# An edge stage of 33 gathered and 16 multiplied tiles: two phases turned into sixteen equal periods

**Profiler page.** The page is one execution under the profiler, slowest core; times in us unless marked ns, Lnnn a source line. Parts: engine busy times, 40 slices in busy tenths (PEclk is TensorE's granted clock), DMA queues, the critical chain, the costliest instruction groups (busy, mean ns, idle before and its releaser), DMA issues. The chain is left out here.

```text
span 1803.7 us, 34156 instructions
## 1 busy us (share of the span) xinstructions
PE 1503.5 (83%) x9917; PEld 1215.4 (67%) x9917; DVE 841.5 (47%) x2104; ACT 571.9 (32%) x1579; POOL 983.1 (55%) x979
## 2 busy tenths in 40 slices
PE   2796988888885999999999777543999999999774
PEld 2663554544454888877778665433999999999563
DVE  5685443444445656655555388750222222222365
ACT  1693222222222333323232044440333333333331
POOL 4365777777777778777777336452333333332000
PEclk8798999999997999999999888756999999999887
DMA  9666666666665554555545545436756578674353
GB/s 312 215 215 185 176 177 168 177 175 176 173 169 143 139 136 132 136 141 136 136 134 146 153 133 159 153 94 178 254 162 226 193 253 271 211 254 141 123 184 121
DMA packets 179792, 313.67 MB, mean 174 GB/s; under 512 B 24039, under 2 KB 119658, under 8 KB 179329
## 3 DMA queue, kind: packets, MB, share of 16 engines
q0 software_dynamic: 51872, 162.28, 32.0%
q1 hardware_dynamic: 125472, 148.21, 25.7%
q10 hardware_dynamic: 2400, 2.62, 0.5%
HBM read 315.57 MB, written 60.78 MB: 209 GB/s over the span
## 5 line engine op out<-in xcount | busy, mean ns | idle before, releaser
L735 POOL DMA_INDIRECT got<-table,idx x627 | 670.7, 1070 | 209.1 <-issue 149.6
L841 PE MATMUL bank<-got,onehot 128*128 128x264 bf16 x1881 | 292.1, 279 | 61.9 <-DMA got<-table,idx 60.3
L890 PE MATMUL bank<-region,kvz 128*128 128x264 bf16 x2352 | 305.9, 276 | 0.0
L841 PEld LDWEIGHTS bank<-got,onehot 128*128 128x128 bf16 x1881 | 173.4, 98 | 147.0 <-DMA got<-table,idx 89.9
L1921 POOL DMA_INDIRECT moe_d<-region,goal x114 | 111.8, 981 | 291.7 <-DVE region L1901 288.3
L890 PEld LDWEIGHTS bank<-region,kvz 128*128 128x128 bf16 x2352 | 226.5, 98 | 28.4
L1876 ACT ACTIVATE region<-bank,b1T 128x128 f32<-128x128 f32 x456 | 130.0, 368 | 336.0 <-PE bank L1832 336.0
L768 ACT CAST kvz<-bank 128x392 bf16<-128x392 f32 x256 | 124.3, 486 | 283.2 <-PE bank L879 282.4
L1901 DVE TENSOR_TENSOR region<-bank,b_bc 128x256 f32<-128x256 f32 x114 | 48.3, 424 | 328.3 <-PE bank L1842 328.3
L850 PE MATMUL bank<-kvz,region 128*128 128x512 f32 x392 | 185.3, 618 | 6.7 <-DVEq L966 6.4
L1545 POOL DMA_INDIRECT slots_x<-region,slot x98 | 98.2, 1002 | 112.3 <-ACT region L1506 69.1
(11 more groups left out here) (291 smaller groups left out, 2069.0 us busy)
## 6 DMA issues: line engine op xcount, KB each, us to landing
region<-in_L_ffn_w SPq DMA_DIRECT2D x116, 512.0 KB
kvz<-in_L_ffn_w SPq DMA_DIRECT2D x112, 512.0 KB
region<-slots_x SPq DMA_DIRECT2D x114, 128.5 KB, 3.6
region<-xnT_d SPq DMA_DIRECT2D x98, 128.0 KB, 2.4
got<-table,idx POOLq DMA_INDIRECT x627, 3.3
region<-moe_d SPq DMA_DIRECT2D x5, 1792.0 KB, 9.9
table<-region SPq DMA_DIRECT2D x6, 1386.0 KB, 5.5
xnT_d<-xnT SPq DMA_DIRECT2D x49, 128.0 KB, 2.3
```

Source lines behind the costliest of these rows:

```text
L735: pool.indirect_dma_start(got[:, i, :, :].rearrange("p q c -> p (q c)"), None, table, bass.IndirectOffsetOnAxis(ap=idx[:, u, i:i + 1], axis=0)
L841: m = pe.matmul(bank[u][:, 0:ROW], onehot[:, i, :], got[:, i, q, :], start=i == 0 and q == 0, stop=i == SLICES - 1 and q == PARTS - 1)
L890: m = pe.matmul(bank[4 + u][:, 0:ROW], pair_counts[u][:, t, :], parts[:, t, q, :], start=t == 0 and q == 0, stop=t == TILES - 1 and q == P ...
```

**Timings so far.**

| | us |
|---|---|
| time, median of 3 runs (lowest to highest) | 1809.72 (1807.03 to 1812.84) |
| the profiled execution's own time | 1805.21 |
| its span | 1803.7 |
| TensorE busy, of the span | 1503.5 (83%) |
| VectorE busy | 841.5 (47%) |
| ScalarE busy | 571.9 (32%) |
| GpSimd busy | 983.1 (55%) |
| indirect gathers of the edge stage (L735), busy, 627 instructions | 670.7 |

**Computes.**

```python
xn = _layernorm(x, axis=-1)
# graph attention: each target sums weighted rows of its sources
e = alpha_src[row] + alpha_dst[col]
e_exp = jnp.exp(e - m[col])
s = jax.ops.segment_sum(e_exp, col, num_segments=n)
att = e_exp / (s[col] + 1e-16)
out = jax.ops.segment_sum(att[:, :, None] * x_proj[row], col, num_segments=n)
...
# mixer: keys and values of all nodes, 8 heads of 64
k = _inst_norm_lastdim(k)
v = _inst_norm_lastdim(v)
dots = jnp.einsum('bhnd,bhne->bhde', k, v)
out = jnp.einsum('bhnd,bhde->bhne', q, dots) / n
...
x = x + gnn + mix
x = x + ffn(_layernorm(x, axis=-1))      # 16 experts, top 2
```

**Patch.** The two phases become sixteen periods. Each period counts one tile (16 octets), then multiplies it, and beside that sums two gathered tiles (24 slices during the counting, 14 during the multiplying) and does three rounds of keys and values. The 33rd gathered tile follows alone. There is one matrix of counts and one pair of PSUM banks for keys and values, where there were two of each. The preparation of the quads moves to the start of the stage, and the two small products of the mixer to its end, inside the last tile. The mixer's query weights are loaded near the end of the stage instead of in the first one; its turned output weights are stored to HBM in the first stage and loaded again at the end. The numbers of gathers, matmuls and one-hot instructions stay as they were.

```diff
@@ constants, buffers, first stage
-KV_LOOP = 6
+KV_EACH = 3
+        wout_d = dram("wout_d", (P, 4 * C))
-        k_n, v_n = kvz[:, 3136:3648], kvz[:, 3648:4160]
-        pair_counts = [kvz[:, b * 3136:(b + 1) * 3136].bitcast(BF16).rearrange("p (t n) -> p t n", n=P)
-                       for b in range(2)]
+        pair_counts = kvz[:, 3136:6272].bitcast(BF16).rearrange("p (t n) -> p t n", n=P)
+                        if t == 26:
+                            sp.wait_ge(su_act, 6)
+                            sp.dma_start(wout_d, woutT.rearrange("p a c -> p (a c)")).then_inc(wout_kept, 16)
-                            pe.wait_ge(w_in, 48)
+                            pe.wait_ge(w_in, 32)
-                    act.dma_start(wq[:, :, :], Wqkv[0:INNER, :].rearrange("(r p) c -> p r c", p=P)).then_inc(w_in, 16)
...
+            k_n, v_n = mixG[:, :, :].rearrange("p a c -> p (a c)"), zeros
-            KB, VB, DB = [bank[2], bank[4]], [bank[3], bank[5]], bank[6]
-            FIRST2 = 2 * (TILES // KV_LOOP)
+            KB, VB, DB, SUM = bank[2], bank[3], bank[6], bank[7]
+            EARLY = 8
+            BUILD_SLICES = 24
+            LAST_TILE = FETCHED - 1
+            def round_of(h, c, k):
+                n = KV_EACH * c + 1 + k
+                return h * (2 * KV_EACH) + n, n % 2, h * KV_EACH + n // 2
+            def all_periods(engine, period):
+                period(0, 0)
+                with engine.Fori(0, DENSE // 2 - 1) as h:
+                    period(h, 1)
+                    period(h, 2)
+                period(DENSE // 2 - 1, 1)
@@ ScalarE
+                    def period(h, c):
+                        p = h * 2 + c
+                        j = p * 2
+                        a, b, last = (round_of(h, c, k)[0] for k in range(KV_EACH))
+                        for s in range(OCTETS):
+                            counts(p, s)
+                            if s == 1:
+                                square(a)
+                            if s == 3:
+                                root(a)
+                            if s == 9:
+                                square(b)
+                            if s == 11:
+                                root(b)
+                            if s == 13:
+                                keep_fetched(j, 0)
+                                indices(j + 2, 0)
+                        square(last)
+                        root(last)
+                        keep_fetched(j + 1, 1)
+                        if not at_end(h, c):
+                            indices(j + 3, 1)
+                        keep_dense(p)
@@ SyncE
+                    sp.wait_ge(dense_done, DENSE + 1)
+                    sp.dma_start(wq[:, :, :], Wqkv[0:INNER, :].rearrange("(r p) c -> p r c", p=P)).then_inc(mix_in, 16)
+                    sp.dma_start(woutT.rearrange("p a c -> p (a c)"), wout_d).then_inc(mix_in, 16)
@@ TensorE
-                    with pe.Fori(0, FIRST2 // 2) as h:
-                        for n in range(PAIR_SLICES):
-                            if n in KV_AT:
-                                k = KV_AT.index(n)
-                                project_kv(h * KV_LOOP + k + 1, (k + 1) % 2, h * (KV_LOOP // 2) + (k + 1) // 2)
-                            sum_rows(h * 2 + n // SLICES, n // SLICES, n % SLICES)
-                            if n - 2 in KV_AT:
-                                dots(h * KV_LOOP + KV_AT.index(n - 2))
-                        for s in range(OCTETS):
-                            if build:
-                                octet(p, u, s)
-                            if use:
-                                all_pairs(p - 1, 1 - u, range(3 * s, 3 * s + 3) if s < OCTETS - 1 else range(3 * s, TILES), p)
-                            for _ in range(2 if s in (5, 10, 15) and not first else 1):
-                                sum_rows(p + FIRST2, u, i)
-                                i += 1
+                        for s in range(OCTETS):
+                            octet(p, s)
+                            if s == 1:
+                                project_kv(*rounds[0])
+                            if s == 9:
+                                project_kv(*rounds[1])
+                            slices_to(BUILD_SLICES * (s + 1) // OCTETS)
+                            if s == 7:
+                                dots(rounds[0][0])
+                            if s == OCTETS - 1:
+                                dots(rounds[1][0])
+                        project_kv(*rounds[2])
+                        for t in range(TILES):
+                            pairs(p, t)
+                            slices_to(min(BUILD_SLICES + (t + 1) // 3, 2 * SLICES))
+                            if t == 32:
+                                dots(rounds[2][0])
...
+                    for i in range(SLICES):
+                        sum_rows(LAST_TILE, LAST_TILE % 2, i)
+                        if i == 3:
+                            pe.wait_ge(zeros_set, 2)
+                            pe.matmul(DB[:, :], zeros[:, 0:P], zeros, start=False, stop=True, skip_group_check=True).then_inc(dots_done, 1)
+                        if i == 8:
+                            mix_1()
+                        if i == 13:
+                            mix_2()
@@ VectorE
+                    prepare_quads()
+                    kv_var_of(0)
+                    scale_k(0)
+                    settle_general()
+                    hot(0, 0)
+                    hot(0, 1)
...
+                    def period(h, c):
+                        p = h * 2 + c
+                        a, b, last = (round_of(h, c, k)[0] for k in range(KV_EACH))
+                        steps.at(p * (3 * KV_EACH) + BEFORE)
+                        if not at_start(h, c):
+                            targets(p * 2, 1)
+                        hot(p, 2)
+                        kv_var_of(a)
+                        hot(p, 3)
+                        scale_k(a)
+                        hot(p, 4)
+                        hot(p, 5)
+                        targets(p * 2 + 1, 0)
+                        hot(p, 6)
+                        kv_var_of(b)
+                        hot(p, 7)
+                        scale_k(b)
+                        targets(p * 2 + 1, 1)
+                        kv_var_of(last)
+                        scale_k(last)
+                        if not at_end(h, c):
+                            hot(p + 1, 0)
+                            hot(p + 1, 1)
+                        targets(p * 2 + 2, 0)
```

More of the change, by code:

```diff
@@ L38 @@
 OCTETS = P // (2 * QUAD)
-KV_LOOP = 6
+KV_EACH = 3
 assert FETCHED + DENSE == TILES and 3 * FETCHED <= P and QUADS == QCH * P
-assert SHIFTS * STEP == P and (LISTS - 1) * P >= NE + P and TILES == 8 * KV_LOOP + 1
+assert SHIFTS * STEP == P and (LISTS - 1) * P >= NE + P
+assert TILES == KV_EACH * DENSE + 1 and FETCHED == 2 * DENSE + 1 and DENSE % 2 == 0
 FIRST_DENSE = FETCHED * P
@@ L289, in build @@
             last_zero, order_in, wext_kept = early_sem("last_zero"), early_sem("order_in"), early_sem("wext_kept")
+            wout_kept = early_sem("wout_kept")
             su_pe, su_act, su_dve, su_pool = early_sem("su_pe"), early_sem("su_act"), early_sem("su_dve"), early_sem("su_pool")
@@ L353, in _ @@
                     sp.wait_ge(wext_kept, 16)
+                    sp.wait_ge(wout_kept, 16)
                     sp.wait_ge(table_out, 16 * stores)
@@ L702, in build @@
             zeros = dotsS[:, :, :].rearrange("p q n -> p (q n)")
+            k_n, v_n = mixG[:, :, :].rearrange("p a c -> p (a c)"), zeros
             HALVES = ((0, 10), (10, SLICES))
-            PAIR_SLICES = 2 * SLICES
-            KV_AT = [PAIR_SLICES * k // KV_LOOP for k in range(KV_LOOP)]
             idx_ready = sem("idx_ready")
@@ L712, in build @@
             k_ready, dots_done = sem("k_ready"), sem("dots_done")
-            eg_dve, zeros_set = sem("eg_dve"), sem("zeros_set")
+            eg_dve, zeros_set, mix_in = sem("eg_dve"), sem("zeros_set"), sem("mix_in")
             dS_ready, g1_done, g1_moved, g_done, g_moved = (sem(n) for n in (
@@ L724, in build, with at_end, at_start @@
             short_of = tmp("short_of", [P, 1])
-            KB, VB, DB = [bank[2], bank[4]], [bank[3], bank[5]], bank[6]
-            FIRST2 = 2 * (TILES // KV_LOOP)
+            KB, VB, DB, SUM = bank[2], bank[3], bank[6], bank[7]
[11 more added lines that the diff above has]
+                period(DENSE // 2 - 1, 1)
+            def at_end(h, c):
+                return isinstance(h, int) and 2 * h + c == DENSE - 1
+            def at_start(h, c):
+                return isinstance(h, int) and 2 * h + c == 0
             with nc.Block() as block:
@@ L741, in _ @@
                         fetch(h * 2 + 1, 1)
-                    fetch(FETCHED - 1, (FETCHED - 1) % 2)
+                    fetch(LAST_TILE, LAST_TILE % 2)
                 @block.scalar
@@ L753, in keep_fetched, with square, root, counts @@
```

(180 more changed lines are left out.)

16 lines of the change are left out of this document (3 added, 13 removed).

**Outcome.** New time over old: 1.0025, so close to no change.

The kernel before takes 1807.45 us (median of 20 runs, 1800.40 to 1812.84), the changed one 1814.00 us (20 runs, 1803.64 to 1817.55). The ratio is 1.0025, 95% interval 1.0013 to 1.0037: a little slower, by 2 to 7 us. The changed kernel's profiled execution took 1810.95 us, its span is 1809.4 us.

A forecast was written before the change was run, and what follows sets the result against it. The prediction took GpSimd's issuing of gathers to bound the edge stage. It summed 1809.7 + 8 (held gathers) + 2 (hand-overs) - 2 (first stage) to about 1817 us, with 1792 to 1845 us 8 times in 10.

The forecast's parts named there:

- What bounds the stage: Edge stage: GpSimd issuing 627 gathers, busy 670.7 us plus gaps, fills all 862.7 us; evening TensorE's load removes nothing.
- The mechanism: Edge stage: a gather starting during a VectorE bf16 one-hot instruction seems held until it ends, 2.11 us against 1.49 us.
- Its size: Gathers hit at random by one-hots: about 0.8 us each, 32 to 64 give 10 to 40 us; taken as +8 us.
- the few us taken back: Edge stage: some one-hot pairs running back to back give a few us back against the random hits.
- The hand-overs of the single buffers: Edge stage periods: one count matrix and one pair of key and value banks leave little room; +2 us allowed in all.
- The first stage: Start of the kernel: the earlier start of the first stage's weights gives 1 or 2 us; the sum takes -2.
- The end: End of the edge stage: the mixer's products hide in the last tile.
- The sum: Whole kernel: 1809.7 + 8 + 2 - 2 = about 1817 us; within 0.3% given 0.25, slower 0.50.
- The way to the other side: Second phase: new order drops most gather stretch; 30 of 78 us saved would give 1780 us; faster given 0.25.

**Why the prediction was right or wrong.**

The main cause: the edge stage takes as long as GpSimd needs to issue 627 gathers back to back, in both kernels. The change keeps their number and makes them longer, 681.9 us against 670.7, because 32 of the 66 one-hot instructions for gathered tiles now begin just ahead of a gather and hold it for over 1 us (1.04 us each at one place of the period, 1.10 us at the other). With all of these instructions but the first tile's cut to one slice, from 1.35 us or more to 0.28 us, the changed kernel took 1769.67 us and the kernel before 1775.85 us: without their delays the change is 6 us faster, where in full it is slower, 1814.00 against 1807.45 us. VectorE's load as such is not the cause: with a reduction put ahead of the 32 instructions VectorE has more to do, and the changed kernel took 1785.84 us.

- **What bounds the stage: right.** The prediction said that GpSimd never waits and that evening TensorE's load removes nothing from the path. TensorE went from 85 and 99 of 100 us busy to 91 and 91, and the gaps between gathers stayed at 191 us against 192. There was one real wait before, of 1.60 us, which the change took away.
- **The mechanism: right.** A gather that starts inside a one-hot instruction on VectorE is held until it ends. Measured, such a gather ends 0.82 us after the instruction, 0.81 to 0.83 us in all 64 gathers that the tests of the changed kernel held. The Trainium skill, "SBUF — State Buffer", section "Who interferes with whom", says that a VectorE instruction with two SBUF inputs contends with a GpSimd instruction that reads SBUF. The trace agrees. By the same section a VectorE instruction with at most one SBUF input, outside the 2-port perf modes, does not contend with GpSimd. For reductions the trace agrees: in the kernel before none of the 48 gathers that started inside the keys' reduction was longer. But one input is no safeguard in itself: a gather of the changed kernel that started inside a cast with one input took 1.09 us and ended 0.82 us after the cast. Which mode the cast ran in, no trace shows.
- **Its size: near by luck.** The prediction took 32 to 64 random hits of 0.8 us and put them at +8 us net. Its 10 to 40 us for them do not follow (32 x 0.8 is already 26 us), and no row gave the few us taken back. The stretch, the gathers' busy time beyond 0.947 us each, grew by 11.2 us: 14.1 more on the tests of the gathered tiles (their one-hot instructions), 3.1 less on the pairs of the multiplied ones. The hits are not random. Two places of the period, right behind another VectorE instruction, cost 1.04 and 1.10 us a period, and the two tests that wait for TensorE's use of the rows only 0.42 and 0.29 us. That these places are the cost is shown: with a 0.68 us reduction ahead of the tests at both places the changed kernel took 1785.84 us, 28 us less, for 28.6 us less stretch.
- **The hand-overs of the single buffers: too large.** 2 us were allowed; the gaps show none. Even with the tests narrowed and 42 us less stretch to hide behind, GpSimd waited for no buffer.
- **The first stage: too small.** 1 or 2 us were given for the query weights' load leaving the first stage. Over nine traces the first gather starts about 4 us earlier without it (144.1 us on average against 148.2). Put back into the changed kernel the load cost 4 to 6 us; taken out of the kernel before it brought 1 us, with an interval up to 5. Its exact worth stays open.
- **The end: right.** The mixer's products hide in the last tile: from the last gather's start to the next stage's first instruction both kernels take 7.4 us.
- **Behind the edge stage: left out.** The sum has no term for what comes after. From the last gather's end to the end of the span the changed kernel took 796.6 us against 793.9, and this stretch is 794.7 to 799.7 us in the six traces of it and its variants, 793.7 to 794.0 in the three of the kernel before and its variants. No run shows where these few us come from.
- **The sum.** The step that failed is the size of the small terms. The hand-overs, put at +2 us, cost nothing, and the first stage, put at -2, gave about -4: together forecast at 0, measured near -4. The prediction had +8 + 2 - 2 = +8, 1817.7 us from a base of 1809.7, and said 1817. In the two traces the stretch from the first gather to the end of the last is 10.0 us longer, the first gather starts 6.9 us earlier, and what follows takes 2.7 us more, which makes +5.8. The medians differ by 6.55 us, and the ratio says 4.5 us, 2 to 7. So the direction was right and the change smaller than forecast: the ratio of 1.0025 lies within 0.3%, where a chance of only 0.25 was placed. The base from three runs was also 2 us above the 20-run median.
- **The way to the other side: not taken.** It needed 30 us less stretch; the pairs gave 3. The reduction ahead of two tests shows that 28 us were there to be had by the position of these tests alone.

**What to carry to other kernels.**

When one engine issues work back to back, sum its busy time and its gaps over the stage first: if they fill it, evening out the load of any other engine changes nothing. Then look at what lengthens the single instruction, since its mean hides it: here 0.95 us at best, 1.07 and 1.09 on average. An order of instructions fixes their phase against that engine in every round of a loop, so such a cost is read by place in the period, and moving one instruction by 0.7 us can be worth more than rebuilding the stage. What moves it matters too: with a memset of 448 columns ahead of the two tests the kernel took 10 us more, with a reduction of 512 columns 28 us less.

**What the runs showed of the hardware.**

- What counts for a gather is what runs on VectorE when it starts. A gather that starts inside a one-hot instruction of two inputs, more than about 0.13 us before its end, ends 0.82 us after it. A test that begins after the gather does not hold it: 0.06 us after it in the kernel before, 0.10 to 0.28 us with the reduction ahead of the tests, the gather took 0.95 us. With the memset ahead of the tests it was held at the same distances (2.40 us with the test 0.15 us behind); why a memset differs from a reduction is open.
- The hold works one way. VectorE's instructions kept their length (a pair 0.69 and 0.97 us) whether or not a gather was under way. The Trainium skill, "SBUF — State Buffer", section "Who interferes with whom", says of the 2-port perf modes that whoever issues first gets the shared ports for the whole instruction and the other fully blocks. If that held for a test of two inputs as well, one that starts 0.28 us after a gather would wait for the gather's end; here it ran 1.48 us as always, so for these gathers the measurement decides.
